# Scatter stage of a graph kernel: coefficients of one scan in PSUM, PSUM tiles that share banks, one-hots 50 wide

**Profile.** How to read it: one execution, slowest core, us unless ns; L and a number is a source line. 1 busy time by engine, 2 the same in 40 slices (tenths; PEclk the granted TensorE clock), 3 DMA queues, 4 the chain that set the end, 5 groups by cost and what they waited for, 6 DMA issues and landing times. The chain is left out here.

```text
span 14887.1 us, 86649 instructions
## 1 busy us (share of the span) xinstructions
PE 2632.1 (18%) x17725; PEld 1921.4 (13%) x17725; DVE 7055.4 (47%) x10087; ACT 4605.4 (31%) x5307; POOL 9921.1 (67%) x10069
## 2 busy tenths in 40 slices
PE   7688888700000000100000100000100000000000
PEld 3366666500000000100000100000100000000000
DVE  8666666677734444444444444444444444311112
ACT  7655555533322222222222222222222222111111
POOL 2277777700177777677777677777677777577776
PEclk9967676655555555555555555555555555555555
DMA  8033333366423333233333233333233332111111
GB/s 311 22 103 104 105 104 104 104 256 252 172 89 95 94 95 94 70 92 95 94 92 95 67 96 94 95 94 92 70 92 96 94 96 91 37 40 42 39 42 37
DMA packets 687000, 1471.85 MB, mean 99 GB/s; under 512 B 312628, under 2 KB 397300, under 8 KB 672228
## 3 DMA queue, kind: packets, MB, share of 16 engines
q1 hardware_dynamic: 275206, 694.30, 13.6%
q0 software_dynamic: 347104, 503.20, 12.9%
q10 hardware_dynamic: 64638, 273.82, 4.6%
HBM read 925.19 MB, written 545.37 MB: 99 GB/s over the span
## 5 line engine op out<-in xcount | busy, mean ns | idle before, releaser
L1417 POOL DMA_INDIRECT arena<-node_rows,di x6272 | 6002.6, 957 | 2026.9 <-issue 1999.4
L1504 DVE SCALAR_TENSOR_TENSOR arena<-ea,arena 128x1120 f32<-128x1120 f32 x224 | 299.3, 1336 | 3960.9 <-DMA arena<-node_rows,di 3960.9
L901 POOL DMA_INDIRECT edge_rows_by_src<-rows_pl,pos_pl x1568 | 1780.6, 1136 | 512.3 <-issue 477.3
L1417 POOL DMA_INDIRECT arena<-source_rows,pair_i x1568 | 1479.5, 944 | 544.4 <-issue 498.9
L1555 DVE TENSOR_TENSOR_SCAN v<-banks,v 128x1421 f32<-128x1421 f32 (+1 forms) x280 | 869.7, 3106 | 1453.2 <-ACT v L1439 1445.5
L1651 PE MATMUL banks<-ident,vc 128*49 128x128 f32 x6 | 2.5, 421 | 8233.9 <-DVE diag L1667 8233.9
L1449 ACT ACTIVATE banks<-d 128x28 f32<-128x28 f32 x224 | 44.3, 198 | 4274.6 <-DVE d L1535 4274.6
L1651 PEld LDWEIGHTS banks<-ident,vc 128*49 128x49 f32 x6 | 0.9, 157 | 8235.6 <-issue 8235.6
L1461 ACT COPY so<-v 128x1372 f32<-128x1372 f32 (+1 forms) x280 | 759.8, 2714 | 181.4 <-DVE v L1555 181.4
L1632 POOL DMA_INDIRECT fx<-state_rows,fix_i x6 | 5.7, 947 | 1158.0 <-POOLq L1568 1052.0
L1510 DVE TENSOR_TENSOR_SCAN banks<-banks,qi 128x1392 f32<-128x1392 f32 x224 | 686.7, 3065 | 7.7
(11 more groups left out here) (354 smaller groups left out, 12301.3 us busy)
## 6 DMA issues: line engine op xcount, KB each, us to landing
state_rows<-so ACTq DMA_DIRECT2D x336, 700.0 KB, 3.2
arena<-fill_rows SPq DMA_DIRECT2D x280, 672.0 KB, 6.1
ea<-edge_attr_by_src SPq DMA_DIRECT2D x224, 560.0 KB, 3.5
arena<-node_rows,di POOLq DMA_INDIRECT x6272
arena<-edge_rows_by_src SPq DMA_DIRECT2D x28, 2408.0 KB, 8.0
er<-edge_rows_by_src SPq DMA_DIRECT2D x28, 2408.0 KB, 8.1
dst_fill_rows<-zeros_cn SPq DMA_DIRECT2D x56, 1134.0 KB
new_d_pl<-dst_fill_rows SPq DMA_DIRECT2D x196, 324.0 KB, 3.2
```

Source lines behind the costliest of these rows:

```text
L901: nc.gpsimd.indirect_dma_start(out=wide, out_offset=bass.IndirectOffsetOnAxis(ap=pos[q][:, j:j + 1], axis=0), in_=rows[q][:, j, :], in_off ...
L1417: nc.gpsimd.indirect_dma_start(out=out, out_offset=None, in_=src, in_offset=bass.IndirectOffsetOnAxis(ap=idx, axis=0)).then_inc(m["g_lande ...
L1504: nc.vector.scalar_tensor_tensor(gh[:, :, 0:RBF], ea[h][:, :, 0:RBF], 0.1, gh[:, :, 0:RBF], ALU.mult, ALU.add).then_inc(m["rows_used"][h], 1)
```

**Old kernel.**

| | us |
|---|---|
| median of 3 runs (lowest to highest) | 14916.66 (14883.72 to 14917.52) |
| profiled execution, its own time | 14888.96 |
| its span in the trace | 14887.1 |
| busy in the span: GpSimd | 9921.1 (67%) |
| VectorE | 7055.4 (47%) |
| ScalarE | 4605.4 (31%) |
| TensorE matmul | 2632.1 (18%) |

**Reference program.**

```
gate = silu(edge_attr @ F1W + F1b) @ F2W + F2b          # one row per edge
gate = gate + (emb[z[src]] * (emb[z[dst]] @ adapt)).sum(-1)
mj   = node_mult[dst]
msg  = gate * h[dst] * (cw * mj)                        # cw from the edge's distance
agg  = segment_sum(msg, src)                            # first layer, by source
for i in range(4):                                      # four more layers, by source
    score = (Q[src] * K[dst]).sum(-1) + 0.1 * (edge_attr * Q[src][:, :40]).sum(-1) + logm[dst]
    alpha = softmax of score over the edges of one source
    h     = layernorm(h + update(h, segment_sum(alpha * (h[dst] @ Wm[i]), src)))
```

**Modification.** The two SBUF buffers of the coefficients of the destination scan (`cfd`) become one buffer in PSUM. The room comes from two pairs of PSUM tiles that share a bank each: the transposed edge attributes with the hidden layer, and the turned one-hots with the gate. For the second pair TensorE now does the counting matmuls first, and waits, before it turns the one-hots, until VectorE has read the gate of the batch before. ScalarE waits for the scan of the batch before ahead of writing the single `cfd`. The high one-hots are made 50 wide in place of 49, and their users read the first 49.

```diff
+                NBE = NB + 1
-                hi1 = [s_(f"hi1_{h}", [P, RT, NB], BF16) for h in range(2)]
+                hi1 = [s_(f"hi1_{h}", [P, RT, NBE], BF16) for h in range(2)]
...
-                cfd = [s_(f"cfd_{h}", [P, DW, RT + 1]) for h in range(2)]
...
-                turn_ps = bank_bf(bank[2])
-                match_ps = psum[:, 3 * 512:5 * 512]
-                eaT_b, hid_b, gate_b = bank[5], bank[6], bank[7]
+                match_ps = psum[:, 2 * 512:4 * 512]
+                eaT_b = hid_b = bank[4]
+                turn_ps, gate_b = bank_bf(bank[5]), bank[5]
+                cfd = psum[:, 6 * 512:6 * 512 + DW * (RT + 1)].rearrange("p (f t) -> p f t", f=DW)
...
-                        hi1[h][:, :, :], iota_b[:, 0:NB].unsqueeze(1).broadcast_to([P, RT, NB]),
-                        hi_s[:, bass.ds(c0, RT)].unsqueeze(2).broadcast_to([P, RT, NB]), ALU.is_equal
+                        hi1[h][:, :, :], iota_b[:, 0:NBE].unsqueeze(1).broadcast_to([P, RT, NBE]),
+                        hi_s[:, bass.ds(c0, RT)].unsqueeze(2).broadcast_to([P, RT, NBE]), ALU.is_equal
...
                             for j in range(RT):
+                                ins = nc.tensor.matmul(counts_ps[:, :, j + 1], lo1[h][:, j, :], hi1[h][:, j, 0:NB],
+                                                       start=True, stop=True)
+                            ins.then_inc(counted, 1)
+                            pe.wait_ge(gate_used, n)
+                            hold()
+                            for j in range(RT):
                                 ins = nc.tensor.transpose(turn_ps[:, j * P:(j + 1) * P], lo1[h][:, j, :],
                                                           ident_b[:, :])
                             ins.then_inc(turned, 1)
-                            for j in range(RT):
-                                ins = nc.tensor.matmul(counts_ps[:, :, j + 1], lo1[h][:, j, :], hi1[h][:, j, :],
-                                                       start=True, stop=True)
-                            ins.then_inc(counted, 1)
...
                             act.wait_ge(hc_ok, n)
-                            nc.scalar.copy(cfd[h][:, :, 1:RT + 1],
+                            act.wait_ge(scanned, n)
+                            nc.scalar.copy(cfd[:, :, 1:RT + 1],
...
                             nc.vector.tensor_tensor_scan(
-                                flat(dsc[h][:, :, :]), flat(cfd[h][:, :, :]), flat(dsc[h][:, :, :]), 0.0,
+                                flat(dsc[h][:, :, :]), flat(cfd), flat(dsc[h][:, :, :]), 0.0,
                                 ALU.mult, ALU.add).then_inc(scanned, 1)
...
-                                hi1[h][:, :, :], ALU.mult).then_inc(got_used, 1)
+                                hi1[h][:, :, 0:NB], ALU.mult).then_inc(got_used, 1)
```

More of the change, by code:

```diff
@@ L961, in _ @@
                                 ins = nc.tensor.matmul(got_ps[:, j * NB:(j + 1) * NB], mates[:, j * P:(j + 1) * P],
-                                                       hi1[h][:, j, :], start=False, stop=True)
+                                                       hi1[h][:, j, 0:NB], start=False, stop=True)
                             ins.then_inc(got, 1)
@@ L974, in _ @@
                 def _(act):
-                    act.wait_ge(prep, 6)
+                    act.wait_ge(prep, 5)
                     with act.Fori(0, RLOOPS) as i:
@@ L1006, in _ @@
                             nc.scalar.copy(row[:, :, C_SRC + 1], src_i[:, bass.ds(c0, RT)])
-                            act.wait_ge(scanned, n)
+                            act.wait_ge(scanned, n + 1)
                             nc.scalar.copy(row[:, :, C_MULT:C_HC],
@@ L1019, in _ @@
                     p.link(nc.vector.memset(carry_on[:, :, 0], 0.0))
-                    for h in range(2):
-                        p.link(nc.vector.memset(cfd[h][:, :, 0], 0.0))
+                    p.link(nc.vector.memset(cfd[:, :, 0], 0.0))
                     p.link(nc.vector.tensor_copy(vcd[:, :], first_d[:, :]))
-                    for s in (hc_ok, hc_ok, got_used, gate_used):
+                    for s in (hc_ok, hc_ok, got_used, gate_used, scanned):
                         nc.vector.sem_inc(s, 1)
@@ L1042, in _ @@
                             nc.vector.tensor_tensor_scan(
-                                flat(dsc[h][:, :, :]), flat(cfd[h][:, :, :]), flat(dsc[h][:, :, :]), 0.0,
+                                flat(dsc[h][:, :, :]), flat(cfd), flat(dsc[h][:, :, :]), 0.0,
                                 ALU.mult, ALU.add).then_inc(scanned, 1)
-                            dve.wait_ge(scanned, n)
+                            dve.wait_ge(scanned, n + 1)
                             nc.vector.tensor_copy(vcd[:, :], dsc[h][:, :, RT]).then_inc(c.sem, 1)
```

**Effect.** New time over old: 0.9914, so faster.

| | kernel before | changed kernel |
|---|---|---|
| median of 4 runs (lowest to highest), us | 14912.28 (14883.72 to 14917.52) | 14779.45 (14768.11 to 14785.86) |
| ratio to before (95% interval) | | 0.9914 (0.9897 to 0.9931) |
| span of the profiled execution, us | 14887.1 | 14784.0 |
| preparing of the scatter stage's DMAs on GpSimd, us | 1780.6 | 1647.9 |

What follows compares the result with a forecast made beforehand. The prediction took GpSimd to bound the scatter stage, at 2293 us of DMA preparing and idle time. Saving 225 of 260 us of excess preparing was to give 14,695 us, between 14,650 and 14,790 us.

Steps and rivals of the forecast that it cites:

- GpSimd sets the pace of the scatter stage: Scatter stage: 1780.6 us of preparing and 512.3 us idle on GpSimd, 11.7 us per batch; other engines only keep up.
- The scan in PSUM stops holding GpSimd: Destination scan: with coefficients in PSUM it should no longer lengthen a DMA, which took 2.29 us against 0.97 undisturbed.
- The later passes show that a scan with its coefficients in PSUM does not hold: Layer passes: their scan reads coefficients from PSUM, and GpSimd's DMAs have a mean of 957 ns, so no excess.
- One-hots 50 wide stop holding it too: High one-hots of the scatter stage: width 50 should remove their 0.34 us per batch, less surely than the scan's hold.
- 225 of the 260 us of excess are saved: Scatter DMAs: excess 1568 x (1136 - 970) = 260 us; 225 us saved, the rest left to other, shorter VectorE instructions.
- the held DMA that the prediction looked at for the scan: Scatter stage: the DMA that starts during the destination scan took 2.29 us, until 0.8 us after the scan's end.
- The total, 14,695 us: Whole kernel: between 14,650 and 14,790 us, high end if one-hots still hold GpSimd or TensorE sets part of the pace.
- TensorE's added wait for the gate: TensorE in the scatter stage: some 0.6 us more per batch, off the path while a batch fits GpSimd's new pace.
- The pace that was given with it for GpSimd: Scatter stage: GpSimd's new time per batch, 10.3 us or so, into which a batch of TensorE must fit.
- Half-clock batches of TensorE: Scatter stage, way to slower: every TensorE batch at 12.4 us adds 140 us, giving 15,055 us; doubted, slower has chance 0.04.

**Why the prediction of the total was right, and which of its terms were off.**

The main cause of the gain: with its coefficients in PSUM, the destination scan has only one SBUF input and no longer holds GpSimd's DMA preparation. In the kernel before it held a DMA in 195 of 196 batches, by 0.96 us per batch, 188 us in all; after the change it held none. GpSimd's preparing fell by 132.7 us, the scatter stage became 132.4 us shorter, and the kernel's median time fell by 132.8 us. With the coefficients alone put back into SBUF the gain was gone (1.0025 of the time before, beside 0.9914 with the change).

Point by point:

- *GpSimd sets the pace of the scatter stage, and all else has only to keep up.* Right. The idle time before its DMAs stayed (512.3 and 512.4 us), and the 132.7 us of preparing that went made the stage 132.4 us shorter.
- *The scan in PSUM stops holding GpSimd.* Right: the DMAs that started 0.06 to 1.31 us into the scan took 1.21 to 2.39 us before and 0.98 us at most after.
- *The later passes show that a scan with its coefficients in PSUM does not hold, as their DMAs have no excess.* The first half is right: of 609 gathers that started during the longest scan of those passes none took more than 0.96 us. The second is not; in the trace of the kernel before the mean of 957 ns hides it:

```profile
L1417 POOL DMA_INDIRECT arena<-node_rows,di x6272: 938/944/2097, 4139.7 to 12657.1; - x196
...
L1504 DVE SCALAR_TENSOR_TENSOR arena<-ea,arena 128x1120 f32<-128x1120 f32 x224 | 299.3, 1336 | 3960.9 <-DMA arena<-node_rows,di 3960.9
```

The three durations are the shortest, the median and the longest in ns. 82 of these gathers lost some 85 us together, and each of them ended 0.81 to 0.82 us after the VectorE instruction of L1504, a sum of two SBUF inputs. The hold is thus at work in the later passes too; no run tried to remove it there.

- *One-hots 50 wide stop holding it too.* Wrong. With 49 again the kernel took 0.9915 of the time before, as against 0.9914, and the high one-hots held DMAs by 0.37 us each in either width. What matters is that both inputs lie in SBUF: with one of them read from PSUM, neither one-hot held a DMA, and the kernel took 0.9843 of the time before. The Trainium skill states such a rule in "SBUF — State Buffer", section "Who interferes with whom": a VectorE instruction with two SBUF inputs contends with a GpSimd instruction that reads SBUF. The traces agree: with one input of the scan, of both one-hots and of the product into the row buffer in PSUM, the longest of 1,568 DMAs took 1000 ns. The same section reports a probe in which `tensor_tensor` did not stall a DMA; here the one-hots, which are `tensor_tensor`, lengthened one from 0.97 to 1.31 us, and the measurement decides.
- *225 of the 260 us of excess are saved, 35 are left to shorter VectorE instructions.* This is the step that failed: 133 us were saved, and (1051 - 971) ns x 1568 = 125 us were left. Already the prices did not fit the total: the held DMA that the prediction looked at for the scan lost 1.32 us, which with 0.34 us for the high one-hots makes 325 us over 196 batches, more than the whole excess of 260; the scan's mean was 0.96 us. And the sum took the excess as a list of fixed costs, from which the change strikes two. But whether an instruction holds a DMA depends on when the DMA starts, and the scan's own hold had set that. It had put the next DMA 0.06 us ahead of the low one-hots, which are as able to hold it; with the hold gone they held a DMA in 76 of 196 batches by 0.75 us each, and the product into the row buffer took 0.10 us per batch in place of 0.01. So of the 0.96 us per batch that the scan gave up, 0.38 came back there, against 0.12 that the high one-hots lost by being hit less often. An instruction that held nothing in the trace before was thus left out of the sum.
- *The total, 14,695 us, with 14,790 as the high end in case the one-hots still hold GpSimd.* The measured 14,779.45 us lies just under that end. The case came about, but that it stayed inside was partly luck: the high one-hots, which the prediction had in mind, left only 0.23 us per batch, 45 us, and the low ones, which it did not have, 57 us.
- *TensorE's added wait for the gate costs some 0.6 us per batch and stays off the path.* Right: the view of waits over 1000 to 2600 us of the changed kernel has both.

```profile
POOL edge_rows_by_src L902 <- issue: 359.7, 1180, 0.3
...
PE banks L927 <- DVE rows_pl L1070: 83.6, 147, 0.8
```

TensorE waits 83.6 / 147 = 0.57 us per batch for the gate, while GpSimd waits for hardly anything but issue. The pace that was given with it for GpSimd, 10.3 us per batch, does not follow from the saving of 225 us, which leaves (2293 - 225) / 196 = 10.55; it became (1647.9 + 512.4) / 196 = 11.0 us.

- *Half-clock batches of TensorE (the one of the earlier trace rows had a granted clock of 0.50) could set the pace, but a faster GpSimd makes its idle time shorter.* It did not come to that. TensorE's wait for the loaded edge attributes fell from 263.6 us to 167.0 us between 1000 and 2600 us. The window of 1000 to 1500 us of the changed kernel, with what PE, PEld, DVE, ACT and POOL were busy, the granted clock, DMA share and GB/s:

```profile
1000.00:1500.00 500.00, 406.53 (x2951) 317.75 (x2949) 358.37 (x601) 316.08 (x530) 387.54 (x370) 0.77 0.35 111
```

The same window of the kernel before had a granted clock of 0.70 with 403.64 us of matmul in 2,771 instructions. TensorE thus did more in nearly the same busy time.

**What to carry to other kernels.**

Where GpSimd's DMA preparation sets the pace, look for the DMAs that take longer than the shortest ones, and for the VectorE instruction that ended a fixed time before each; then move one input of every such instruction to PSUM, the ones that hold nothing yet included, since removing one hold shifts the others into its place. Here the scan alone gave 133 us, net of what the others took back, and all of them together 249 us (14827.76 - 14579.06). The same search in the later passes of this kernel finds the instruction of L1504, with some 85 us in the profiled run of the kernel before; that gain was not tried. An excess that depends on when two engines meet must not be summed as if each part stood by itself.

**What the runs showed of the hardware.**

A hold does not show as waiting: GpSimd's DMA just looks longer, 2.29 us in place of 0.97, while its idle time stays at 0.30 us. Only a DMA whose start falls into the VectorE instruction is held: one that had begun 0.06 us ahead of the low one-hots took 0.97 us with 1.21 us of them beside it. The very edges of the instruction do not hold either: the three DMAs of the kernel before that started less than 0.03 us into the scan took 0.97 us, and so did those that started in the last 0.15 us of the product into the row buffer. And two engines that interfere can fall into step: the scan's hold led, by the 1.08 us from its end to the next DMA's start, to a hit of the high one-hots in 195 of 196 batches and of the low ones in none; without it the hits were 119 and 76, and with the coefficients back in SBUF 195 and none again. Why the scan held DMAs for longer (1.15 us per batch in place of 0.96) when its coefficients were put back into a single SBUF buffer was seen only as an earlier start of the DMA within the scan; what moved it was not tried.
